# Queries transposed by DMA instead of TensorE and VectorE, with rearranged row buffers, in a fused attention and mixture-of-experts kernel

**Profiler page.** How to read it: one execution, slowest core, us unless ns; L and a number is a source line. 1 busy time by engine, 2 the same in 40 slices (tenths; PEclk the granted TensorE clock), 3 DMA queues, 4 the chain that set the end, 5 groups by cost and what they waited for, 6 DMA issues and landing times. The chain is left out here.

```text
span 9127.7 us, 210912 instructions
## 1 busy us (share of the span) xinstructions
PE 8298.8 (91%) x72068; PEld 4822.1 (53%) x72068; DVE 5825.8 (64%) x11625; ACT 4557.1 (50%) x7066; POOL 3768.5 (41%) x4974
## 2 busy tenths in 40 slices
PE   4466669999999999999999999999999999899999
PEld 3333335555555555555555555555555555477777
DVE  7889986667766666667666666677666764122222
ACT  3476765555555555555555555555555554111111
POOL 0056654444444444444444444444444443111111
PEclk7666679999999999999999999999999999899999
DMA  9952136656666666655666666566666666566665
GB/s 367 342 201 106 61 109 165 168 159 158 165 158 170 171 166 168 162 159 158 161 165 170 170 165 167 157 159 164 160 171 170 169 160 167 159 243 240 240 238 186
DMA packets 934928, 1618.35 MB, mean 177 GB/s; under 512 B 552456, under 2 KB 572936, under 8 KB 933904
## 3 DMA queue, kind: packets, MB, share of 16 engines
q1 hardware_dynamic: 840880, 1318.82, 47.0%
q0 software_dynamic: 93152, 287.65, 13.4%
HBM read 1103.63 MB, written 407.16 MB: 166 GB/s over the span
## 5 line engine op out<-in xcount | busy, mean ns | idle before, releaser
L864 PE MATMUL e_y<-e_xt,e_w 128*128 128x512 f16 x14520 | 3531.1, 381 | 20.6 <-issue 11.1
L1181 POOL TENSOR_TENSOR a_pl<-a_p,a_ph 128x512 f16<-128x512 f32 x1024 | 1289.9, 1261 | 2464.9 <-ACT a_ph L955 2464.0
L954 ACT ACTIVATE a_p<-a_sc,a_escale 128x512 f32<-128x512 f32 x1882 | 1295.4, 688 | 1964.2 <-PE a_sc L721 1932.5
L1347 DVE TENSOR_REDUCE a_nmax<-a_mx 128x2 f32<-128x512 f32 x2048 | 1402.9, 687 | 1266.7 <-PE a_mx L738 1255.5
L864 PEld LDWEIGHTS e_y<-e_xt,e_w 128*128 128x128 f16 x14520 | 1373.1, 98 | 1406.6 <-issue 52.3
L890 PE MATMUL e_y<-e_w,e_yt 128*128 128x512 f16 x7480 | 1819.0, 379 | 29.2 <-DVE e_yt L1505 17.1
L955 ACT ACTIVATE a_ph<-a_sc,a_escale 128x512 f16<-128x512 f32 x1882 | 1285.8, 683 | 0.0
L890 PEld LDWEIGHTS e_y<-e_w,e_yt 128*128 128x128 f16 x7480 | 705.2, 97 | 788.8 <-DVE e_yt L1505 42.2
L738 PE MATMUL a_mx<-a_ks,a_qs 96*128 96x256 f16 x4096 | 842.0, 289 | 197.8 <-DVE a_nmax L1347 196.8
L721 PE MATMUL a_sc<-a_qs,a_ks 128*128 128x512 f16 x1882 | 740.9, 394 | 159.1 <-ACT a_ph L955 141.4
L1368 DVE TENSOR_TENSOR a_pl<-a_p,a_ph 128x512 f16<-128x512 f32 x1024 | 755.0, 737 | 147.3 <-ACT a_ph L955 146.1
(11 more groups left out here) (208 smaller groups left out, 10638.9 us busy)
## 6 DMA issues: line engine op xcount, KB each, us to landing
e_w<-w_parts SPq DMA_DIRECT2D x935, 512.0 KB, 3.4
h_w<-w_parts SPq DMA_DIRECT2D x425, 512.0 KB, 6.6
w_parts<-w_parts SPq DMA_DIRECT2D x136, 512.0 KB, 4.9
a_x<-in_x SPq DMA_DIRECT2D x64, 1024.0 KB, 6.3
a_xres<-in_x SPq DMA_DIRECT2D x64, 1024.0 KB, 6.3
out<-a_xres SPq DMA_DIRECT2D x64, 1024.0 KB, 8.2
xn_parts<-a_xhl SPq DMA_DIRECT2D x64, 1024.0 KB, 8.3
xn_parts<-e_xg SPq DMA_DIRECT2D x56, 1024.0 KB, 13.3
```

Of the source, the lines that this page charges most:

```text
L864: last = pe.matmul(Y[:, bank, :], w1r[:, t % RING, h, pw, :], xT[:, px, h, :], start=r == 0, stop=r == 3 * HT - 1)
L954: act.activation(PF[:, q, :], src, ACT.Exp, scale=escale[:, sp_:sp_ + 1])
L1181: pool.tensor_tensor(PL[:, kv % 2, q // 2, q % 2, :], PF[:, q, :], PH[:, kv % 2, q // 2, q % 2, :], ALU.subtract).then_inc(n["p_low"], 1)
L1347: dve.reduce_max(nmax[:, half, kv * G + 2 * gp:kv * G + 2 * gp + 2], MX[:, q % 2, :, :], AX.X, negate=True).then_inc(n["maxed"], 1)
```

**Timings so far.**

- median of 3 runs: 9140.43 us
- profiled execution, its own time: 9129.42 us
- span of the profile: 9127.7 us
- mean granted TensorE clock: 0.948
- TensorE matmul busy: 8298.8 us (91%)
- VectorE busy: 5825.8 us (64%)
- ScalarE busy: 4557.1 us (50%)
- GpSimd busy: 3768.5 us (41%)
- queue q1 (all hardware DMA), share of 16 engines: 47.0%

**Reference program.**

```python
def layer(x, ctx):                                  # x [64, 256, 1024], ctx [64, 256, 256]
    q = layernorm(x)
    s = einsum('bkgsd,bktd->bkgst', heads(q), heads(ctx)) / sqrt(32)
    x = x + merge(einsum('bkgst,bktd->bkgsd', softmax(s), heads(ctx)))
    t = layernorm(x)
    vals, e = top_k(t @ router_w.T, 2)              # 8 experts, two per token
    w = softmax(vals)
    for each token and each of its two experts:     # hidden width 704
        gate, up = split(t @ w1[e].T)
        x += w * ((silu(gate) * up) @ w2[e].T)
    return x
```

**Patch.** q of a batch is laid out per head as 128 columns (high, low, high again, zeros) in one buffer instead of two, and eight DMA transposes per batch, issued by the sync engine in pairs in slots 0, 1, 3 and 5, write it to `QS`; VectorE writes the second copy of the high part (`high_q_again`). The transposes of q by TensorE and the copies by VectorE are gone. High and low parts of q are made in slots 6 and 7 instead of 5 and 6. Of the weighed rows of an expert block, tile 1 goes to the buffer of tanh, tiles 0 and 3 share one row buffer, and tile 2 has the other. The last stage turns its gathered rows by two DMA transposes per block, issued after the loads of the next block's w1.

```diff
-        qsrc = sb("a_qsrc", [P, 2, 2, NH, 2 * D], F16)
+        qsrc = sb("a_qsrc", [P, 2, NH, P], F16)
...
+        HOME = (0, 2, 1, 0)
+        def rows_of(c):
+            return th[:, :, :].rearrange("p a b -> p (a b)") if c == 1 else rows[:, HOME[c], :]
...
+            def turn_q(b, j):
+                if j == 0:
+                    sp.wait_ge(n["q_low"], b * 2 + 2)
+                    sp.wait_ge(n["q_again"], b * 2 + 2)
+                at_least(sp, n["scores"], (b - 1) * 32 + 4 * (2 * j + 2))
+                settle(sp, sp_passed)
+                for c in range(2):
+                    to = QS[:, 2 * j:2 * j + 2, :].rearrange("p v (g c s) -> p (v g) c s", g=G, c=2)[:, :, c, :]
+                    sp.dma_start_transpose(to, qsrc[:, c, 8 * j:8 * j + 8, :].rearrange("p h d -> p (h d)"))\
+                        .then_inc(q_in[j], 16)
...
                 for k in range(8):
+                    if k in (0, 1, 3, 5) and on(i - 1):
+                        turn_q(i - 1, (k + 1) // 2)
...
                 if q == 0:
-                    pe.wait_ge(n["q_there"], b * 4 + (kv // 2 + 1))
+                    pe.wait_ge(q_in[kv // 2], b * 32 + 32)
...
-            def turn_q(i, k, par, fused):
...
-                for hp in range(4):
-                    for c in range(2):
-                        head = 8 * j + 2 * hp
-                        last = pe.transpose(TR[:, 2 * hp + c, :],
-                                            qsrc[:, 1 - par, c, head:head + 2, :].rearrange("p a b -> p (a b)"),
-                                            ident16[:, :])
-                last.then_inc(n["q_turned"], 1)
...
-            def high_q(b, par, c):
-                at_least(act, n["q_turned"], (b - 1) * 4)
+            def high_q(b, c):
+                if c == 0:
+                    for j in range(KV // 2):
+                        at_least(act, q_in[j], b * 32)
...
-                    at_least(act, rows_out[c % 2], m * 32 + 16 * (c // 2))
+                    if HOME[c] == 0:
+                        at_least(act, rows_out[0], m * 32 + 16 * (c // 3))
+                    else:
+                        at_least(act, rows_out[HOME[c]], m * 16)
+                    if c == 1:
+                        act.wait_ge(low, m * IT + IT)
...
-            def q_out(i, k):
...
+            def high_q_again(b, c):
+                dve.wait_ge(n["q_high"], b * 2 + (c + 1))
+                dve.tensor_copy(qsrc[:, c, :, 2 * D:3 * D], qsrc[:, c, :, 0:D]).then_inc(n["q_again"], 1)
...
 # run_experts
+            def turn(b, c):
+                sp.wait_ge(x_in[c], b * 16 + 16)
+                settle(sp, sp_passed)
+                sp.dma_start_transpose(xT[:, :, :, c * P:(c + 1) * P].rearrange("p a t s -> p (a t) s"),
+                                       xg[:, c, :]).then_inc(turned[c], 16)
...
                     for j in range(FT):
                         sp.wait_ge(y1_there, i * FT + (j + 1))
                         load_w1(j, e)
+                    for c in range(TT):
+                        turn(i + 1, c)
...
             def one(i):
-                pe.wait_ge(x_there, i * GR + GR)
+                for c in range(TT):
+                    pe.wait_ge(turned[c], i * 16 + 16)
...
                 for g in range(GR):
-                    if more(i):
-                        turn(pe, i + 1, g)
```

More of the change, by code:

```diff
@@ L457, in fuse @@
         scattered = sem("scattered")
-        rows_out = [sem("e_rows_out0"), sem("e_rows_out1")]
+        rows_out = [sem("e_rows_out0"), sem("e_rows_out1"), sem("e_rows_out2")]
         xg_in = [sem("e_xg_in0"), sem("e_xg_in1")]
@@ L469, in fuse @@
                      "ctx_max", "ctx_all", "ctx_chain", "k_high", "k_low", "escaled", "v_made",
-                     "q_turned", "q_there", "k_turned", "k_there", "max_scores", "maxed",
+                     "q_again", "k_turned", "k_there", "max_scores", "maxed",
                      "max_turned", "max_high", "max_low", "scores", "exps", "p_low", "pv", "vscaled",
@@ L486, in fuse @@
         w2_in = [sem(f"e_w2_in{m}") for m in range(IT)]
+        q_in = [sem(f"a_q_in{j}") for j in range(KV // 2)]
         x_turned = [sem("e_x_turned0"), sem("e_x_turned1")]
@@ L545, in y2_ends, with rows_were_out @@
             return [(f - UPS) // ROW for f in piece(at_) if f >= UPS and (f - UPS) % ROW == ROW - 1]
+        HOME = (0, 2, 1, 0)
+        def rows_of(c):
+            return th[:, :, :].rearrange("p a b -> p (a b)") if c == 1 else rows[:, HOME[c], :]
+        def rows_were_out(eng, blocks, done):
+            at_least(eng, rows_out[0], blocks * 32)
+            settle(eng, done)
+            for s in (1, 2):
+                at_least(eng, rows_out[s], blocks * 16)
         def wait_par(eng, sems, b, par, each=16):
@@ L604, in load_slots @@
                 settle(sp, sp_passed)
-                for s in range(2):
-                    at_least(sp, rows_out[s], (m - 1) * 32)
+                rows_were_out(sp, m - 1, sp_passed)
                 settle(sp, sp_passed)
@@ L685, in _ @@
         def _(pe):
-            pe.wait_ge(filled, 3)
-            pe.wait_ge(rows_cleared, 3)
+            pe.wait_ge(filled, 4)
+            pe.wait_ge(rows_cleared, 2)
             def values(i, k, par):
@@ L766, in turn_x @@
                     pe.wait_ge(n["x_low"], b * 2 + 2)
[L767 to L772, removed]
+                if k == 0:
+                    pe.wait_ge(n["k_there"], i * 2 if on(i) else 2 * B)
+                at_least(pe, n["x2_there"], b * 4 + k)
                 for t in range(HT):
@@ L784, in turn_k @@
                     pe.wait_ge(n["k_there"], i * 2 + 1)
-                elif on(i - 1):
-                    pe.wait_ge(n["q_there"], (i - 1) * 4 + 4)
+                else:
+                    at_least(pe, n["k_there"], i * 2)
+                    at_least(pe, n["x2_there"], (i - 3) * 4)
                 for kv in range(KV):
@@ L907, in iteration @@
                     score(i, k, par, 0, fused)
-                    turn_q(i, k, par, fused)
                     experts(i, 8 * k, par, fused)
@@ L938, in _ @@
         def _(act):
-            act.wait_ge(filled, 3)
+            act.wait_ge(filled, 4)
             def exps(i, k, par, q, fused):
@@ L977, in norm_x @@
                                scale=rs1[:, c:c + 1]).then_inc(n["xn_done"], 1)
-            def high_q(b, par, c):
-                at_least(act, n["q_turned"], (b - 1) * 4)
+            def high_q(b, c):
+                if c == 0:
+                    for j in range(KV // 2):
+                        at_least(act, q_in[j], b * 32)
                 act.wait_ge(n["xn_done"], b * 2 + (c + 1))
-                act.activation(qsrc[:, par, c, :, 0:D], xin[:, c, :].rearrange("p (h d) -> p h d", d=D),
+                act.activation(qsrc[:, c, :, 0:D], xin[:, c, :].rearrange("p (h d) -> p h d", d=D),
                                ACT.Copy).then_inc(n["q_high"], 1)
@@ L1018, in bend @@
                     act.wait_ge(scl_in[slot], (m - slot) * 8 + 16)
+                    at_least(act, rows_out[2], m * 16)
                     act.activation(th[0:HALF, 0, :], Y[0:HALF, mpar, :], ACT.Tanh, scale=scl[0:HALF, slot, 3:4])\
@@ L1042, in weigh @@
                 if half == 0:
-                    at_least(act, rows_out[c % 2], m * 32 + 16 * (c // 2))
-                act.activation(rows[:, c % 2, half * (H // 2):(half + 1) * (H // 2)], Y[:, (mpar + FT + g) % 2, :],
+                    if HOME[c] == 0:
+                        at_least(act, rows_out[0], m * 32 + 16 * (c // 3))
+                    else:
+                        at_least(act, rows_out[HOME[c]], m * 16)
+                    if c == 1:
+                        act.wait_ge(low, m * IT + IT)
+                act.activation(rows_of(c)[:, half * (H // 2):(half + 1) * (H // 2)], Y[:, (mpar + FT + g) % 2, :],
                                ACT.Copy, scale=gate[:, c:c + 1]).then_inc(weighed, 1)
@@ L1070, in iteration @@
                     if on(i) and k == 6:
-                        high_q(i, par, 1)
+                        high_q(i, 0)
                     experts(i, 8 * k + 1, par, fused)
@@ L1080, in iteration @@
                         norm_x(i, 0)
-                    if on(i) and k == 5:
-                        high_q(i, par, 0)
+                    if on(i) and k == 6:
+                        high_q(i, 1)
                     if on(i - 4) and k == 6:
@@ L1102, in _ @@
             pool.memset(ones[:, :], 1.0).then_inc(filled, 1)
+            pool.memset(qsrc[:, :, :, 3 * D:P].rearrange("p c h d -> p (c h) d"), 0.0).then_inc(filled, 1)
             pool.memset(ksrc[:, :, :, 3 * D:3 * D + 2], 1.0).then_inc(filled, 1)
@@ L1137, in add_rows @@
                     pool.wait_ge(n["x1_stored"], (m + 8) * 16)
-                    for s in range(2):
-                        at_least(pool, rows_out[s], m * 32)
+                    rows_were_out(pool, m, passed)
                 settle(pool, passed)
@@ L1142, in add_rows @@
```

(37 more changed lines are left out.)

**After the run.** The kernel now needs 1.0% more time.

The changed kernel takes 9233.49 us (median of 4 runs, 9223.06 to 9241.14) against 9140.69: a ratio of 1.0102, 95% interval 1.0084 to 1.0119. It is slower by about 93 us, where 218 us less were forecast.

A forecast was written before the change was run, and what follows sets the result against it. It took TensorE as the limit in steps with expert blocks and in the last stage, VectorE in the other steps. 138 + 15 - 55 + 80 + 40, about 218 us less, gave 8920 us, range 8810 to 9070.

The forecast's parts named there:

- New waits at the turn of the step: Fused steps: transposes of expert rows, x and q's first pair crowd the in-order queue, costing 1 us a step, 55 us.
- q's transposes leave TensorE: Steps with expert blocks: TensorE loses q's transposes, gaining 138 us, plus 15 us of the idle time before them.
- The row buffers free ScalarE, not TensorE: Expert blocks' row buffers: the change to them relieves ScalarE but not the limiting TensorE, so it gains nothing.
- The steps without expert blocks: The 12 steps before expert blocks: VectorE's copies go, up to 9.6 us a step, 115 us; counted as 80 us gained.
- The last stage: Final blocks: TensorE loses 62.3 us of transposes and some idle time, against 20 us of new waits; 40 us gained.
- The strongest way to the other side: Transposes behind weights and stores land late, 208 + 150 us of new waits against 293 gained, 9205 us; slower 0.14.

**Why the prediction was wrong.**

The measured outcome has one main cause: **the next batch's x is loaded some 3.4 us later, and the load and the store of x1 (a batch's rows after attention) behind it stand in the sync engine's in-order queue closer ahead of the transpose that TensorE waits for at the turn of each step** (the end of slot 7, where the up products of the next expert block need the last of four transposed tiles of expert rows). The load waits until the low part of q is made, and the change moved the second half of that from slot 6 to slot 7; in the median step the load now goes out 4.7 us ahead of the rows of maxima (4 KB that the scores are shifted by) that precede this transpose, instead of 8.1. Holding the queue at this load, in a kernel that otherwise had only the new row buffers, raised the time from 9095.7 to 9355.0 us; issuing the load behind the last tile's transpose, with nothing else moved in the changed kernel, lowered it from 9233.5 to 8905.2. TensorE's wait for the transposed expert rows went from 9.4 to 313.7 us with the change.

Point by point:

- *New waits at the turn of the step: 1 us each, 55 us.* This is the step that failed. It named the place, transposes of expert rows, x and q's first pair crowding an in-order queue, and mis-sized it: the wait for expert rows grew by 304 us, 5.5 us a step. The forecast priced added traffic and not the gate of a transfer already in the queue. Traffic isn't the cause: moving q's preparation to slots 6 and 7, with q still transposed by TensorE, took the kernel with the row buffers from 9095.7 to 9334.4 us. (A step lasts 119 us, 6548.7 us over 55 blocks, and not the 106 that the added traffic was set against; the DMA engines' share rose from 0.62 to 0.70 only, so the traffic itself did fit.)
- *What an idle TensorE costs.* Left out of the sum. After 6.4 us of idle time in one step of the changed kernel's trace the granted clock fell from 1.00 to 0.50, and two groups of six matmuls took 5.34 us instead of 2.92 at the full clock; in the kernel before, after 2.4 us of idle time at the same place, they took 4.44. When the load was held back, the wait grew by 160 us and the time by 259; the mean clock of the fused blocks fell from 1.00 to 0.98 there.
- *q's transposes leave TensorE: 138 us and 15 of idle time.* Right in kind, a third too large. With the last tile's transpose issued ahead of the load in both, q by DMA was worth 98.5 us in the fused blocks, and 64.4 where the load was late in both (those blocks took 6777.6 and 6713.2 us). The busy time of q's transposes overstates what they held up: eight of them are busy 0.61 us, but the next products start 0.45 us after their first, and four such groups in each of 52 steps make 94 us, an estimate from those rows.
- *The row buffers free ScalarE, not TensorE: nothing.* Wrong by 43 us: alone they gave 9095.7 us, ratio 0.9953. In the kernel before, ScalarE waited 306.1 us for the adds that empty the row buffers; this held its exponentials, and TensorE's score waited 87.5 us for those. That wait covered the next one: once it had fallen to 3.2 us, TensorE waited 96.3 us for the transposed rows.
- *The steps without expert blocks: 80 us.* It was 16 us, though VectorE's load fell from 763.74 to 693.50 us of the 830 between 470 and 1300 us. (The first expert matmul of the kernel before ran at 1325 us, so the stretch up to 1500 that the forecast read already held expert blocks.) The trace shows TensorE waiting 84.1 us for the rows of maxima in 6 waits, the longest 19.7, where it was 10.1 us in 4. In the first six steps nine or ten stores of 1 MB that blank the scratch rows go into the same queue in slot 3, and after them the rows of maxima and now q's transposes. That this is the cause is read from the trace and not shown by a run.
- *The last stage: 40 us.* Right in size, by luck in its parts: from the last up product of the fused blocks to the end it takes 36.5 us less. The new waits counted for each block are absent from 24 of the 25. The first block's up matmuls waited 41.9 us for their transposed rows, in one single wait, where the kernel before waited 32.4 us for the gathered rows themselves; this idle time, counted as partly saved, grew.
- *The strongest way to the other side*, transposes that land behind weights and stores, 4 us a step, is what happened in the fused blocks, but by a late load and not by more transfers. That its 9205 us come close to 9233.5 is luck: 150 us of its waits belonged to the last stage, where the first block's was the only one, and it kept the 80 us of the steps without expert blocks.

The sum of the fused blocks, from the profiles: row buffers -38.4 us (6548.7 to 6510.3), the moved slots +267.3 (6510.3 to 6777.6), q by DMA with the load late -64.4; together the 164.5 that was measured.

On the order of a queue, the Trainium skill says under "DMA: Bandwidth & Descriptors", section "Two DMAs through the same engine are not ordered", that within one queue of one DMA engine descriptors start in order but are pipelined. The runs agree with a start in order: with the load of 1 MB moved from ahead of the last tile's transpose to behind it, and that transpose still issued 1.5 us after the rows of maxima, the wait went from 313.7 to 89.3 us.

**What to carry to other kernels.**

When a change moves work between slots, look at which transfer waits for that work to free a buffer, and then at everything behind this transfer in its queue: an in-order queue hands a few microseconds of delay from a transfer that nobody is in a hurry for to one that the limiting engine stands waiting for. Put the transfer with the nearest deadline first in the queue; here, issuing the last tile's transpose ahead of the load, the store and the rows of maxima turned a loss of 93 us into a gain of some 340 (8800.2 us). A wait of an engine that is not the limit may hold up the one that is, and cover a second limit behind it. A delay at the turn of a step is to be priced with the clock that TensorE loses after it, and work that leaves TensorE by the time at which the next product starts, not by its busy time.

**What the runs showed of the hardware.**

By an estimate from the hardware queue's totals, a DMA transpose was far from the price of a plain load. The changed kernel moves 160.5 MB more on that queue (1479.33 against 1318.82) in 644,672 more packets, some 249 bytes each, and its packets' time grew from 47.0% of 9127.7 us to 57.2% of 9239.4, by 995 us of all 16 engines. If all of this is put down to the added transposes, they moved some 161 GB/s, against 367 in the first slice of the kernel before, where the DMA engines are as good as always busy with plain loads and stores. Landing times don't settle it: 512 KB of expert rows landed 5.6 us after issue in the kernel before, at best 4.3, and plain loads of 512 KB of weights 3.4 in the fused blocks and 6.6 in the last stage.

The Trainium skill, "Advanced Engine Details and Errata", section "X-Bar Transpose (TRN2)", has transposes as fast as regular DMAs, at 350 to 400 GB/s. This case's trace differs, by the estimate above, and the measurement decides. The traffic was still not what made the changed kernel slow: with the last tile's transpose issued first and the same transfers, it ran in 8800.2 us at a mean DMA share of 0.76 from 1900 to 7700 us.

The issue of a transpose also occupies the sync engine: 1.3 us each as a rule for q's, up to 9.9 us in the changed kernel, and everything behind it waits for that too. In one step of each kernel the issue of the last tile of expert rows took 3.04 us before and 6.24 us in the changed kernel, where the load of x went out closer ahead of it.
